# A transformer layer in 16 batches: another layout of a step over its eight slots

**Trace summary.** The page is one execution under the profiler, slowest core; times in us unless marked ns, Lnnn a source line. Parts: engine busy times, 40 slices in busy tenths (PEclk is TensorE's granted clock), DMA queues, the critical chain, the costliest instruction groups (busy, mean ns, idle before and its releaser), DMA issues.

```text
span 328.8 us, 8642 instructions
## 1 busy us (share of the span) xinstructions
PE 291.4 (89%) x3252; PEld 181.4 (55%) x3252; DVE 251.9 (77%) x388; ACT 223.1 (68%) x339; POOL 118.4 (36%) x253
## 2 busy tenths in 40 slices
PE   6296899999999999999999999999999999989762
PEld 6184555565655656565656556565656565554321
DVE  4727886888878897978888788979788887787622
ACT  3204285878686777868786877777687868675780
POOL 3323343534433343535344333334353444211100
...
DMA packets 24772, 18.69 MB, mean 57 GB/s; under 512 B 4668, under 2 KB 22556, under 8 KB 24732
## 3 DMA queue, kind: packets, MB, share of 16 engines
...
...
## 4 chain that ended last, share of the span: by engine, by line
PE 77%; ACT 9%; issue 6%; DVE 6%; POOL 1%; POOLq 0%; ACTq 0%; DVEq 0%
PE ctx_bank L842 20%; PE work L865 19%; PE st_pair L817 10%; PE s_pair L831 7%; PE work L894 5%; PE work L872 5%; PE work L858 4%; ACT probs L511 3%; PE work L946 3%; PE st_pair L879 2%; PE work L933 2%; ACT xT L569 2%; DVE neg_max L622 2%; ACT xT_hi L569 1%; ACT qk L520 1%
## 5 line engine op out<-in xcount | busy, mean ns | idle before, releaser
L622 DVE TENSOR_REDUCE neg_max<-s_pair 128x4 f32<-128x1024 f32 x124 | 150.7, 1215 | 39.6 <-PE s_pair L831 37.7
L511 ACT ACTIVATE probs<-st_pair,exp_scale 128x1024 f32<-128x1024 f32 x124 | 138.4, 1116 | 41.6 <-PE st_pair L817 41.5
L842 PE MATMUL ctx_bank<-probs,v_ext 128*32 128x256 f32 x1024 | 69.5, 388 | 6.9 <-issue 3.8
L865 PE MATMUL work<-r_hi,w 128*128 128x256 f16 x256 | 60.4, 276 | 3.8 <-DVE w L761 2.1
L500 ACT ACTIVATE r_hi<-work 128x512 f16<-128x512 f32 x64 | 36.5, 593 | 35.5 <-PE work L865 29.5
L865 PE MATMUL work<-r_lo,w 128*128 128x256 f16 x256 | 60.0, 275 | 0.0
L817 PE MATMUL st_pair<-q_rows,k_rows 34*128 34x256 f16 x496 | 48.8, 275 | 8.2 <-ACT probs L511 7.4
L463 POOL TENSOR_SCALAR max_down<-neg_max 128x16 f32<-128x16 f32 x32 | 8.2, 256 | 128.5 <-DVE neg_max L622 128.5
L596 DVE SCALAR_TENSOR_TENSOR r_lo<-work,r_hi 128x512 f16<-128x512 f32 x64 | 42.3, 680 | 7.6 <-ACT r_hi L500 7.6
L831 PE MATMUL s_pair<-k_rows,q_rows 34*128 34x256 f16 x496 | 47.9, 271 | 0.2 <-DVE neg_max L622 0.2
L842 PEld LDWEIGHTS ctx_bank<-probs,v_ext 128*32 128x32 f32 x1024 | 29.3, 109 | 31.7 <-issue 18.9
(11 more groups left out here) (100 smaller groups left out, 353.4 us busy)
## 6 DMA issues: line engine op xcount, KB each, us to landing
k_rows<-k_scratch SPq DMA_DIRECT2D x64, 64.0 KB
...
k_scratch<-qk_part SPq DMA_DIRECT2D x32, 64.0 KB, 2.1
q_scratch<-qk_part SPq DMA_DIRECT2D x32, 64.0 KB, 2.1
...
q_rows<-max_rows SPq DMA_DIRECT2D x64, 4.0 KB
q_rows<-zeros SPq DMA_DIRECT2D x32, 8.0 KB
```

Of the source, the lines that this page charges most:

```text
L511: nc.scalar.activation(probs[j // 2 % 2][:, j % 2 * 2:j % 2 * 2 + 2, :, :].rearrange("p h k q -> p (h k q)"), pairs[j % len(pairs)][:, :], ...
L622: nc.vector.tensor_reduce(out=neg_max[:, j // QUARTER, :, j % QUARTER, :], in_=pairs[j % len(pairs)][:, :].rearrange("p (x q k) -> p x q k ...
L842: last = mm(ctx_bank[VC * j:VC * (j + 1), g % 2 * SEQ:(g % 2 + 1) * SEQ], v_ext[s.par(lag)][:, kt, GROUP * g + j, :], probs[g % 2][:, j, k ...
L865: last = mm(b[:, (m % 2) * SEQ:(m % 2 + 1) * SEQ], w1[:, kk, m * P:(m + 1) * P], part[:, kk, :], start=kk == n == 0, stop=kk == FB - 1 and ...
```

**Timings so far.**

| | us |
|---|---|
| median of 3 runs (lowest, highest) | 333.4 (333.23, 333.51) |
| the profiled execution | 330.62 |
| its span, first to last instruction | 328.8 |
| TensorE busy, mean granted clock | 291.4 (89%), 0.972 |
| VectorE busy | 251.9 (77%) |
| ScalarE busy | 223.1 (68%) |
| GpSimd busy | 118.4 (36%) |

**Computes.**

```python
xn = _layernorm(x, axis=-1)
x = x + attention(xn) + ffn(xn)
# attention: q, k, v = (xn @ w.T) * s + b, split into 16 heads of 8
#   scores = q @ k.T / sqrt(8); attn = softmax(scores); ctx = attn @ v
#   result = (ctx @ w_o.T) * s_o + b_o
# ffn: h = concat([xn, -xn]); w = where(bool, 1, -1)
#   h = relu(s0 * (h @ w0)) * 2; h = relu(s1 * (h @ w1)) * 2; h = s2 * (h @ w2)
#   widths 512, 512, 128
```

**Change tried.** The pieces of a step get other slots, and with them other banks. On TensorE a slot is now: scores for the maxima j, the other work, then scores for the exponential j+1 (of the next step's first slot at j = 7). The new places are l1 block 3 and the transposed maxima of half 1 at j = 0; context groups 2 and 3 together at j = 1 (one step late); first half of l0 and both tiles of l2 at j = 2; second half of l0, v and xT at j = 3; context groups 0 and 1 together at j = 4; maxima of half 0 and qk at j = 5; o and l1 block 0 at j = 6; l1 blocks 1 and 2 at j = 7. The projection of a batch is so made in the step before its first layer. `probs` gets four buffers. The transposed maxima are padded to 128 columns (`max_part` is zeroed once). ScalarE, VectorE, POOL and SyncE follow the same order.

For the first batch ScalarE's queue stores and loads the q rows while SyncE's does the k rows, and ScalarE, no longer VectorE, makes the second layer's weights. The 30 idle transposes of step 0 go; 6 stand before the first qk, 4 at the end of step 0. In steps 16 and 17, 4 more stand in each of the slots 2, 3, 5, 6 and 7. The core of the diff:

```diff
-LAST_STEP = BATCH + 2
-WARM_START, WARM_FIRST_STEP = 16, 30
-L2_LAG = 1
+FIRST_STEP, LAST_STEP = -2, BATCH + 3
+WARM_START, WARM_QK, WARM_ROWS, WARM_END = 16, 6, 4, 4
 TURN = 32
-BANK = {"qk": 0, "l0b": 0, "l1a": 0, "l0a": 1, "l1b": 1, "max1": 2, "l2": 2, "max0": 2, "o": 2}
+WORK = {"l0a": 0, "max0": 0, "o": 0,
+        "l0b": 1, "qk": 1, "l1b": 1,
+        "max1": 2, "l2": 2, "v": 2, "xT": 2, "l1a": 2}
...
-        probs = [sb(f"probs{n}", [P, GROUP, TT, SEQ], f32) for n in range(2)]
+        probs = [sb(f"probs{n}", [P, GROUP, TT, SEQ], f32) for n in range(GROUPS)]
...
+        def store_q(s, eng, part, ready, stored):
+            s.wait(eng, ready, 1, -1, 1)
+            eng.dma_start(q_scratch[:, part], qk_part[:, part, 0, :]).then_inc(stored, 16)
+        def load_q_rows(s, eng, lag):
+            s.wait(eng, hi_stored, 32, lag, 32)
+            s.wait(eng, lo_stored, 32, lag, 32)
+            for par in range(2):
+                q_src = q_scratch[par * DH:(par + 1) * DH].rearrange("d (a x) e t -> (d a) x (e t)", x=1)
+                eng.dma_start(q_rows[s.third(lag)][par * TILE:par * TILE + ROWS, :],
+                              q_src.to_broadcast([DH * PARTS, PARTS, COLS])).then_inc(rows_loaded, 16)
...
+                    if j == 6 and s.first == -1:
+                        second_layer_weights(0)
+                        store_q(s, act, 0, hi_ready, hi_stored)
+                        store_q(s, act, 1, lo_ready, lo_stored)
+                        second_layer_weights(1)
...
+                    if j == 4 and s.first == 0:
+                        load_q_rows(s, act, 0)
...
-            def context(s, lag, g):
-                s.wait(pe, probs_ready, HALF, lag, 2 * (g + 1))
-                s.wait(pe, ctx_turned, 2, lag, g // 2)
-                if g == 0:
+            def context(s, lag, half):
+                s.wait(pe, probs_ready, HALF, lag, QUARTER * (half + 1))
+                s.wait(pe, ctx_turned, 2, lag, half)
+                if half == 0:
                     s.wait(pe, v_ready, 1, lag, 1)
-                for kt in range(TT):
-                    for j in range(GROUP):
-                        last = mm(ctx_bank[VC * j:VC * (j + 1), g % 2 * SEQ:(g % 2 + 1) * SEQ], v_ext[s.par(lag)][:, kt, GROUP * g + j, :],
-                                  probs[g % 2][:, j, kt, :], start=kt == 0, stop=kt == TT - 1)
+                for g in range(2 * half, 2 * half + 2):
+                    for kt in range(TT):
+                        for j in range(GROUP):
+                            last = mm(ctx_bank[VC * j:VC * (j + 1), g % 2 * SEQ:(g % 2 + 1) * SEQ],
+                                      v_ext[s.par(lag)][:, kt, GROUP * g + j, :],
+                                      probs[g][:, j, kt, :], start=kt == 0, stop=kt == TT - 1)
                 last.then_inc(ctx_psum, 1)
             def max_to_rows(s, lag, half):
                 s.wait(pe, max_parts_ready, 2, lag, half + 1)
                 b = take_bank(s, f"max{half}")[:, :].bitcast(f16)
-                nc.tensor.transpose(b[0:2 * HROWS, 0:P],
-                                    max_part[:, half].rearrange("p x r h t -> p (x r h t)"), ident16[:, :]
-                                    ).then_inc(maxT_psum, 1)
+                nc.tensor.transpose(b[:, 0:P], max_part[half][:, :], ident16[:, :]).then_inc(maxT_psum, 1)
...
             def step(s):
                 for j in range(HALF):
-                    if s.first == 0 and j == 4:
-                        keep_warm(WARM_FIRST_STEP)
                     if s.first == 1 and j == 0:
                         pe.wait_ge(ones_loaded, 96)
-                    if s.has(2):
-                        scores_for_exp(s, j)
                     if s.has(1):
                         scores_for_max(s, j)
-                    if j == 0 and s.has(0):
-                        s.wait(pe, xT_copied, 2, 0, 2)
-                        for n in range(2):
-                            last = mm(work[0][:, n * SEQ:(n + 1) * SEQ], w_sb[:, n, :], xT[s.par(0)][:, :],
-                                      start=True, stop=True)
-                        last.then_inc(qk_psum, 1)
+                    if j == 0 and s.has(1):
+                        layer1_block(psum("l1b"), 3).then_inc(l1_psum, 1)
                     if j == 0 and s.has(2):
                         max_to_rows(s, 2, 1)
                     if j == 1 and s.has(3):
-                        context(s, 3, 3)
-                    if j == 1 and s.has(0):
+                        context(s, 3, 1)
+                    if j == 2 and s.has(0):
                         if s.first == 0:
                             pe.wait_ge(w0_ready, 1)
                         s.wait(pe, xT_split, 1, 0, 1)
                         layer0(s, 0, take_bank(s, "l0a"))
-                        layer0(s, 1, take_bank(s, "l0b"))
-                    if j == 2 and s.has(2):
-                        context(s, 2, 0)
                     if j == 2 and s.has(1):
                         if s.first == 1:
-                            pe.wait_ge(w12_ready, 3)
+                            pe.wait_ge(w2_ready, 1)
                         s.wait(pe, r1_ready, 2, 1, 2)
-                        layer2_tile(take_bank(s, "l2"), 0)
+                        b = take_bank(s, "l2")
+                        layer2_tile(b, 0)
+                        layer2_tile(b, 1).then_inc(l2_psum, 1)
+                    if j == 3 and s.has(0):
+                        layer0(s, 1, take_bank(s, "l0b"))
                     if j == 3 and s.has(1):
-                        layer2_tile(psum("l2"), 1).then_inc(l2_psum, 1)
-                    if j == 3 and s.has(0):
-                        if s.first == 0:
-                            pe.wait_ge(w12_ready, 2)
-                        s.wait(pe, r0_ready, 2, 0, 2)
-                        layer1_block(take_bank(s, "l1a"), 0)
+                        b = take_bank(s, "v")
+                        for kt in range(TT):
+                            last = mm(b[:, kt * HID:(kt + 1) * HID], xT[s.par(1)][:, kt * P:(kt + 1) * P],
+                                      w_sb[:, 2, :], start=True, stop=True)
+                        last.then_inc(v_psum, 1)
+                    if j == 3 and s.has(-1):
+                        b = psum("xT") if s.has(1) else take_bank(s, "xT")
+                        s.wait(pe, xn_ready, 1, -1, 1)
+                        for tt in range(TT):
+                            c = (TT + tt) * P
+                            last = nc.tensor.transpose(b[:, c:c + P], xn[:, tt, :], ident[:, :])
+                        last.then_inc(xT_psum, 1)
+                    if j == 3 and s.first == -1:
+                        pe.wait_ge(most_ready, 1)
+                        mm(work[0][:, 2:3], ones_f32[:, :], most_qk[:, :], start=True, stop=True
+                           ).then_inc(most_psum, 1)
+                        keep_warm(WARM_QK)
                     if j == 4 and s.has(2):
-                        context(s, 2, 1)
-                    if j == 4 and s.has(1):
+                        context(s, 2, 0)
+                    if j == 5 and s.has(1):
                         max_to_rows(s, 1, 0)
-                    if j == 4 and s.has(0):
-                        layer1_block(psum("l1a"), 1).then_inc(l1_psum, 1)
-                    if j == 5 and s.has(0):
-                        layer1_block(take_bank(s, "l1b"), 2)
-                    if j == 5 and s.has(3):
+                    if j == 5 and s.has(-1):
+                        b = take_bank(s, "qk")
+                        s.wait(pe, xT_copied, 2, -1, 2)
+                        for n in range(2):
+                            last = mm(b[:, n * SEQ:(n + 1) * SEQ], w_sb[:, n, :], xT[s.par(-1)][:, :],
+                                      start=True, stop=True)
+                        last.then_inc(qk_psum, 1)
+                    if j == 6 and s.has(3):
+                        b = take_bank(s, "o")
                         s.wait(pe, ctxT_ready, 1, 3, 1)
-                        b = take_bank(s, "o")
                         for q in range(TT):
                             last = mm(b[:, q * HID:(q + 1) * HID], ctxT[:, q * P:(q + 1) * P], w_sb[:, 3, :],
                                       start=True, stop=True)
                         last.then_inc(o_psum, 1)
-                    if j == 6 and s.has(2):
-                        context(s, 2, 2)
                     if j == 6 and s.has(0):
-                        layer1_block(psum("l1b"), 3).then_inc(l1_psum, 1)
-                    if j == 7 and (s.has(1) or s.has(-1)):
-                        s.wait(pe, v_ready, 1, 2, 1)
-                        if s.has(0):
-                            s.wait(pe, r1_ready, 2, 0, 1)
-                    if j == 7 and s.has(1):
-                        for kt in range(TT):
-                            last = mm(work[0][:, kt * HID:(kt + 1) * HID], xT[s.par(1)][:, kt * P:(kt + 1) * P],
```

(31 more changed lines are left out.)

386 lines of the change are left out of this document (200 added, 186 removed).

**Outcome.** Faster: a run takes 7.6% less time than it did.

| | before | after |
|---|---|---|
| median (lowest, highest) | 333.3 (333.0, 333.5) | 309.0 (305.6, 309.3) |
| the profiled execution, its span | 330.62, 328.8 | 309.31, 307.5 |
| TensorE busy | 291.4 (89%) | 286.2 (93%) |
| VectorE, ScalarE busy | 251.9, 223.1 | 250.4, 227.0 |

The ratio is 0.924, with a 95% interval from 0.916 to 0.931. One execution of the changed kernel took 398.9 us at a mean clock of 0.65 and is left out of the ratio and of the range; without it the median would be 308.6. Forecast were 310.2 us and a range from 302 to 322. The profiled execution took 309.31, where 307.4 was forecast.

The account below looks back on a forecast made before the run. TensorE was taken as the bound. Start -2.9, step 1 -1.5, steps 2 to 16 -19.9 and tail +1.1 gave -23.2: 307.4 us for the profiled execution, 310.2 for the median, range 302 to 322.

Parts of the forecast that it names:

- The bound and the middle steps: 14 middle steps, bound by TensorE: from 18.04 to 16.65 us each, 19.5 us less in all.
- The waits: TensorE in a middle step: 0.82 at the step's end before qk and 0.24 before a context, both to go.
- the floor of 1.72: Least time of a slot, from the loop scores, VectorE's maximum, scores; said to add 0.13 in slot 0.
- The start: Up to the first scores: 30 transposes and l1 block 3 gone, slow-clock matmuls added; -2.9 us, first scores at 22.7.
- I take 13.8: Step 1, bound by VectorE and the xT wait: from 15.30 to 13.8 us, -1.5.
- the six transposes: Before the first qk: they delay it by 0.4 to 0.8 us, which falls on the first store.
- the second queue: At the start: saves SyncE four DMA issues of 0.6 to 0.7 us but loads ScalarE; booked at nothing.
- Steps 16 and 17 and the end: Last steps: -0.4 us in step 16 from the clock, +0.7 at the end, including 0.85 for a two-group last context.
- A: Middle steps: the bound goes over to loops between engines; three waits of 0.25 make a step 17.4, total 320.7; 20%.
- B: Step 16: transposes do not keep the clock, the slow stretch stays and they cost time; 313.4 us; 7%.
- C: Middle steps: rows of the maxima come late for the exponential's scores; a step of 19.55, total 350.8; 4%.
- D: Middle steps: the layout moves waits and removes none; period near 18.0, total 329.7; 5%.

Follow-up runs that it names:

- b_fill7: Kernel before with only l1 block 3 moved from slot 6 to the end of slot 7, behind v and xT: 328.3 us, ratio 0.986.
- a_late: Changed kernel with GpSimd's zero fills of max_part and v_ext back in step 0 instead of step -1: 302.8 us, ratio 0.915.
- b_early: Kernel before with GpSimd's fills of v_ext moved early, from step 0 to step -1: 333.4 us, ratio 1.002.
- a_late1q: Changed kernel with the fills back in step 0 and all first q row stores and loads in SyncE's queue: 304.4 us, ratio 0.914.
- a_noqk: Changed kernel without the six idle transposes ahead of the first qk: 306.9 us, ratio 0.926.
- a_best: Changed kernel with late fills, no transposes before qk, last batch's group 2 context in slot 6 of step 17, 6 transposes in its slot 0: 303.7 us.
- a_noend: Changed kernel without the 4 idle transposes in each of ten slots of steps 16 and 17: 310.0 us, ratio 0.931.
- b_pairs: Kernel before with contexts of two groups at once in the old layout and four buffers of probs: 348.2 us, ratio 1.051.
- a_unpair: Changed kernel with contexts taken apart into single groups, in slots 0, 1, 4 and 5: 317.8 us, ratio 0.957.
- a_latenoend: Changed kernel with fills in step 0 and without the idle transposes of steps 16 and 17: 306.5 us, ratio 0.924.

**Why the prediction was right, by its steps.**

*The bound and the middle steps: mechanism right, size 4 us short.* TensorE was the bound and stayed it, and both named savings came: the waits went and the joined pieces cost less. Both were mis-sized, in opposite directions. The waits were booked at 0.82 + 0.24 = 1.06 in a step, but TensorE was idle for only 0.81: the list of pieces gives 16.98, the profile 17.23 of busy time. TensorE's own time was booked to fall by 0.33 (16.98 to 16.65) and fell by 0.80 (17.23 to 16.43). Of this the contexts are 0.28, as booked (0.14 a pair); the third layer is 0.21 (0.10 booked) and qk 0.21 (nothing booked). Together the step shown is 1.61 shorter and not 1.39, which is 3.1 of the 4 us over 14 steps; the others of them that are a little shorter (mean 16.36) make up about the rest. Undoing the joined contexts and the padding gives back 12.3 of the 23.9 us; the other 11.6 were not taken apart in the changed layout, and b_fill7's 7.2 in the old one is the nearest measure of them.

The prediction also held two sums of the same work that do not agree. Its list of slots adds up to 16.31, and to 16.44 with the floor of 1.72 in slot 0; its sum of pieces is 16.53, and with about 0.12 for the floor this became the 16.65 that was used. The list was the better one: 16.43 measured, every slot right within 0.03 but slot 3 (1.85 for 1.75) and slot 6 (1.95 for 2.06), which cancel.

*The start: wrong.* "Sum -2.9: first scores at 22.7" failed, measured 26.06; and step 1, "I take 13.8", took 15.03. With the fills put back the sum comes out, as a_late shows (22.11, 13.44). What wasn't priced is that the change moves GpSimd's two fills of 128x1024 f32 by a step, to lie beside VectorE's first xn: this part of the diff wasn't in the sum at all. Shown: xn 0.60 to 2.20, undone by a_late, made again by b_early. The six profiles of changed kernels with early fills have their first scores at 24.75 to 26.32, mean 25.5; the four with late fills at 21.45 to 23.65, mean 22.4: 3.1 us for a delay of 1.6. The rest is TensorE's slow pace behind the delay, which is in the rows; but a_late1q has this pace at its first qk with late fills, so how much of it the fills cause is not shown. In step 1, two of the six took 13.45 as the late ones did, so its 1.6 us hang on where the clock falls, not on the fills alone. Which work keeps the clock there is open. Of the other two terms the six transposes cost 1.1 with early fills (a_noqk) and 0.7 with late ones (a_best's start against a_late's), where 0.4 to 0.8 was booked; the second queue brought nothing, as booked.

*Steps 16 and 17 and the end: in the tail the sign was right, the size short by 1.3.* The last context took 1.93 instead of 1.07, the 0.85 that was booked. The slow clock moved from step 16 to step 17, where it took 1.2 on one context (3.12 against 1.93). The idle transposes were booked as what keeps the clock in step 16; a_noend shows that it stays there without them, and they pay only in step 17. a_late's tail, at full clock, is +1.4 against before, near the +1.1.

*The rivals.* A (loops between engines, 20%): not here, but it decides in b_pairs and in slot 2 of a_unpair. B (transposes don't keep the clock): it had step 16 slow and the transposes a cost; step 16 is at 1.00, and without them the tail is longer (a_noend, a_latenoend). C (rows late): the reader came 4.5 us after the copy, as the 4.1 of the prediction said, and the queue was free. D (waits only moved): the waits are gone from the chain. Of the signs named for "right", TensorE's busy time of over 16.2, the missing waits and the last context of 1.9 came; steps of 16.5 to 16.8 (16.43), first scores at 22 to 23.5 (26.06) and a full clock in step 17 (0.60) did not.

That the total was near is luck: 4.0 too little gain was booked in the steps and 5.9 too much in the start, step 1 and the tail. The last 2.8 us of the 310.2, for the median above the profiled execution, also had no counterpart: here the median lies 0.3 below it.
